# Expert, down and router weights arrive with the contracted side on the partitions

**Profile.** One profiled execution on the slowest core, in us unless ns is written; L12 is line 12 of the kernel. 1 busy time (PEld: TensorE's weight loads), 2 busy tenths in 40 slices (PEclk: granted clock), 3 DMA queues, 4 the chain that ended last, 5 costly groups with the idle time before them and its releaser, 6 DMA issues.

```text
span 1003.0 us, 18438 instructions
## 1 busy us (share of the span) xinstructions
PE 899.5 (90%) x6039; PEld 659.4 (66%) x6039; DVE 732.9 (73%) x1280; ACT 428.0 (43%) x703; POOL 401.2 (40%) x542
## 2 busy tenths in 40 slices
PE   4699999999886869999999999999998677788998
PEld 3355555565444658888888888888886455556775
DVE  6778787878884555899679967997677656676654
ACT  5166665656446223232323233333452233446553
POOL 7755454546125013323233333232486545644000
PEclk9599999999977879999999999999999889999999
DMA  6322222222102156323232323213444546530011
GB/s 188 102 91 74 89 75 85 79 82 85 52 2 66 31 119 159 111 62 108 65 104 63 106 67 106 64 63 103 147 110 126 112 104 149 114 81 3 1 42 42
DMA packets 70872, 86.04 MB, mean 86 GB/s; under 512 B 19690, under 2 KB 54794, under 8 KB 67738
## 3 DMA queue, kind: packets, MB, share of 16 engines
q1 hardware_dynamic: 66922, 82.76, 30.3%
q10 hardware_dynamic: 3888, 2.49, 0.9%
HBM read 68.60 MB, written 16.02 MB: 84 GB/s over the span
## 4 chain that ended last, share of the span: by engine, by line
PE 70%; DVE 10%; DMA 9%; POOL 5%; issue 3%; ACT 1%; SPq 1%; DVEq 0%; ACTq 0%; POOLq 0%
PE psum L1897 12%; PE psum L1899 12%; PE psum L1898 12%; PE psum L1830 6%; PE psum L2210 4%; PE psum L1816 4%; DMA Qst<-max_rows 4%; DVE row_max L1274 3%; PE psum L1788 3%; DMA Qg<-rows_m 3%; PE psum L2053 2%; PE psum L2182 2%; PE psum L2056 2%; PE psum L1803 2%; PE psum L1910 1%
## 5 line engine op out<-in xcount | busy, mean ns | idle before, releaser
L808 POOL TENSOR_TENSOR hid_lo<-hid,hid_hi 128x512 fp32r<-128x512 f32 x96 | 127.8, 1332 | 288.0 <-ACT hid_hi L1068 287.9
L1274 DVE TENSOR_REDUCE row_max<-psum 128x2 f32<-128x512 f32 x256 | 159.7, 683 | 25.4 <-PE psum L1788 24.9
L1897 PE MATMUL psum<-XT_hi,wgu_hi 128*128 128x512 f32 x384 | 154.9, 403 | 0.1
L1899 PE MATMUL psum<-XT_hi,wgu_lo 128*128 128x512 f32 x384 | 150.8, 393 | 0.0
L1898 PE MATMUL psum<-XT_lo,wgu_hi 128*128 128x512 f32 x384 | 150.4, 392 | 0.0
L999 ACT ACTIVATE probs<-psum 128x1024 f32<-128x1024 f32 x128 | 124.3, 1022 | 56.0 <-PE psum L1816 55.9
L1108 ACT ACTIVATE silu_g<-psum 128x512 f32<-128x512 f32 x96 | 57.5, 599 | 167.8 <-PE psum L1899 165.5
L1420 DVE TENSOR_TENSOR gated<-psum,silu_g 128x512 f32<-128x512 f32 x96 | 66.1, 689 | 79.0 <-PE psum L1899 58.4
L1788 PE MATMUL psum<-Kst,Qst 96*128 96x256 bf16 x512 | 93.3, 286 | 13.7 <-DMA Kst<-st_scratch 8.0
L1816 PE MATMUL psum<-Qst,Kst 128*128 128x256 bf16 x512 | 80.2, 282 | 14.4 <-DMA Qst<-max_rows 14.1
L1428 DVE TENSOR_TENSOR hid<-gated,share 128x512 f32<-128x512 f32 x96 | 80.3, 837 | 4.6 <-DMA share<-comb_scratch 4.6
(11 more groups left out here) (292 smaller groups left out, 1720.5 us busy)
## 6 DMA issues: line engine op xcount, KB each, us to landing
share<-comb_scratch SPq DMA_DIRECT2D x64, 192.0 KB, 3.0
share<-comb_scratch SPq DMA_DIRECT2D x64, 128.0 KB, 3.1
st_scratch<-parts SPq DMA_DIRECT2D x16, 384.0 KB, 2.7
share<-comb_scratch SPq DMA_DIRECT2D x64, 64.0 KB, 2.6
Qst<-st_scratch SPq DMA_DIRECT2D x16, 192.0 KB
Kst<-st_scratch SPq DMA_DIRECT2D x16, 192.0 KB
raw_gu<-_L_ffn_gate_up_proj_dram SPq DMA_DIRECT2D x32, 96.0 KB, 2.1
raw_d<-in_L_ffn_down_proj_dram SPq DMA_DIRECT2D x16, 192.0 KB, 2.9
```

The source lines that it names most:

```text
L808: nc.gpsimd.tensor_tensor(hid_lo[:, rs % 3, :], hid[:, rs % 2, :], hid_hi[:, rs % 3, :].bitcast(FP32), ALU.subtract).then_inc(hid_lo_done, 1)
L1274: nc.vector.tensor_reduce(row_max[:, h, :], front_bank(n + h).rearrange("p (t m) -> p t m", t=2), AX.X, ALU.max).then_inc(front_used, 1)
L1897: mm(out_ap, w_hi_ap, m_hi, start=first, stop=False)
L1899: return mm(out_ap, w_lo_ap, m_hi, start=False, stop=final)
```

**Old kernel.**

| | before |
|---|---|
| median of 3 runs | 1006.16 us |
| the profiled execution, its own time | 1004.84 us |
| its span in the profile | 1003.0 us |
| TensorE busy | 899.5 us (90%) |
| VectorE busy | 732.9 us (73%) |
| ScalarE busy | 428.0 us (43%) |
| GpSimd busy | 401.2 us (40%) |
| mean granted TensorE clock | 0.956 of full speed |

**Computes.**

```python
x = x + jnp.tanh(g_xattn[0]) * _L0_xattn_ref(_layernorm(x, axis=-1), ctx_2048, ctx_2048, ...)
x = x + jnp.tanh(g_ffn[0]) * _L0_ffn_ref(_layernorm(x, axis=-1), gate_weight, gate_up_proj, down_proj)
...
def _L0_ffn_ref(hidden_states, gate_weight, gate_up_proj, down_proj):
    x = hidden_states.reshape(-1, H)                       # (2048, 256)
    probs = softmax(x @ gate_weight.T, axis=-1)            # gate_weight (32, 256)
    ...                                                    # top 8, kept up to 0.8, renormalised
    def body(acc, params):                                 # one expert
        w_gu, w_d, ce = params                             # (192, 256), (256, 96), (2048,)
        g, u = jnp.split(x @ w_gu.T, 2, axis=-1)
        h = jax.nn.silu(g) * u
        return (acc + h @ w_d.T * ce[:, None], None)
    out, _ = jax.lax.scan(body, zeros, (gate_up_proj, down_proj, combine.T))
```

**Patch.** The host lays out three weights with the contracted side first. A period's weights then come in two transfers, each partition's data in one piece; ScalarE and VectorE read them from SBUF; TensorE's turns of them, the semaphores `w_psum` and `gate_psum` and the use of banks 4 and 5 for them go. The router's weights are loaded at the start of the kernel. The slot of raw weights is free when the low parts are done, where before it was when the turns were done.

```diff
+        gate_T = sb("gate_T", [128, 2, EXPERTS])
...
-        gate_nat = entry_sb("gate_nat", [EXPERTS, D])
...
-        raw_gu = tmp("raw_gu", [128, 2, 2, TILES, D])
-        raw_d = tmp("raw_d", [128, 2, 2, TILES * 128])
+        raw_gu = tmp("raw_gu", [128, 2, TILES, 4 * 128])
+        raw_d = tmp("raw_d", [128, 2, TILES, 2 * 128])
...
+            sp.dma_start(gate_T[:], gate_w).then_inc(gate_loaded, 16)     # among the loads at the start
...
             sp.wait_ge(front_used, LAST0)
-            sp.dma_start(gate_nat[:], gate_w).then_inc(gate_loaded, 16)
...
                 if rp >= 2:
-                    hold(sp, w_psum, p * 6 - 6)
-                for c, rows, e, i in SEGMENTS:
-                    for k in range(2):
-                        sp.dma_start(raw_gu[rows[0]:rows[1], slot, k, c, :],
-                                     gate_up_rows(gate_up, p, e, k * INTER + i, rows[1] - rows[0])).then_inc(raw_loaded, 16)
-                for k in range(2):
-                    sp.dma_start(raw_d[:, slot, k, :].rearrange("o (e i) -> o e i", e=4),
-                                 down_cols(down, p)[128 * k:128 * k + 128]).then_inc(raw_loaded, 16)
+                    hold(sp, w_lo, p * 6 - 6)
+                sp.dma_start(raw_gu[:, slot].rearrange("p c r -> p (c r)"), gate_up[p]).then_inc(raw_loaded, 16)
+                sp.dma_start(raw_d[:, slot].rearrange("p c r -> p (c r)"), down[p]).then_inc(raw_loaded, 16)
...
-            def w_high(p, slot, k, n):
-                act.wait_ge(w_psum, n + 1)
+            def w_high(p, slot, k):
+                if k == 0:
+                    act.wait_ge(raw_loaded, p * RAW_COUNT + RAW_COUNT)
                 c = k // 2
-                if k % 2 == 0:
-                    nc.scalar.copy(wgu_hi[:, slot, c].rearrange("p k r -> p (k r)"), bank(5)).then_inc(w_hi, 1)
-                else:
-                    nc.scalar.copy(wd_hi[:, slot, c].rearrange("p k r -> p (k r)"), psum[:, 5, 0:256]).then_inc(w_hi, 1)
+                hi, raw = ((wgu_hi, raw_gu), (wd_hi, raw_d))[k % 2]
+                nc.scalar.copy(hi[:, slot, c].rearrange("p k r -> p (k r)"), raw[:, slot, c]).then_inc(w_hi, 1)
...
                 c = k // 2                                                # w_low, VectorE
-                if k % 2 == 0:
-                    hi, lo, src = wgu_hi[:, slot, c], wgu_lo[:, slot, c], bank(5)
-                else:
-                    hi, lo, src = wd_hi[:, slot, c], wd_lo[:, slot, c], psum[:, 5, 0:256]
-                nc.vector.tensor_tensor(lo.rearrange("p k r -> p (k r)"), src,
-                                        hi.rearrange("p k r -> p (k r)").bitcast(FP32), ALU.subtract).then_inc(w_lo, 1)
+                hi, lo, raw = ((wgu_hi, wgu_lo, raw_gu), (wd_hi, wd_lo, raw_d))[k % 2]
+                nc.vector.tensor_tensor(lo[:, slot, c].rearrange("p k r -> p (k r)"), raw[:, slot, c],
+                                        hi[:, slot, c].rearrange("p k r -> p (k r)").bitcast(FP32), ALU.subtract).then_inc(w_lo, 1)
...
             pe.wait_ge(front_used, LAST0)
-            pe.wait_ge(gate_loaded, 16)
-            for k in range(2):
-                last = nc.tensor.transpose(psum[:, 4, ...], gate_nat[:, 128 * k:128 * k + 128], ident[0:EXPERTS, 0:EXPERTS])
-            last.then_inc(gate_psum, 1)
...
-            def write_weights(p, slot, k, n, rn):
-                if k == 0:
-                    pe.wait_ge(raw_loaded, p * RAW_COUNT + RAW_COUNT)
-                if rn >= 1:
-                    pe.wait_ge(w_lo, n)
-                ...
-                last.then_inc(w_psum, 1)
...
-                for k in EARLY_WEIGHTS[tt]:
-                    write_weights(0, 0, k, k, k)
...
-                    if i in PREP_STEPS and rp + 1 < PERIODS:
-                        k = PREP_STEPS.index(i)
-                        write_weights(p + 1, (rp + 1) % 2, k, p * 6 + (6 + k), 6)
...
-RAW_COUNT = 16 * (2 * len(SEGMENTS) + 2)
+RAW_COUNT = 16 * 2
...
+    v = inputs["L0_ffn_gate_up_proj"].reshape(PERIODS, 4, 2, INTER, D).transpose(0, 2, 1, 3, 4).reshape(PERIODS, 2, TILES, 128, 2, 128)
+    inputs["L0_ffn_gate_up_proj"] = v.transpose(0, 5, 2, 1, 4, 3).reshape(PERIODS, 128, TILES * 4 * 128)
+    v = inputs["L0_ffn_down_proj"].reshape(PERIODS, 4, D, INTER).transpose(0, 1, 3, 2).reshape(PERIODS, TILES, 128, D)
+    inputs["L0_ffn_down_proj"] = v.transpose(0, 2, 1, 3).reshape(PERIODS, 128, TILES * D)
+    inputs["L0_ffn_gate_weight"] = inputs["L0_ffn_gate_weight"].reshape(EXPERTS, 2, 128).transpose(2, 1, 0)
```

More of the change, by code:

```diff
@@ L309, in program @@
         moe_xn = sem("moe_xn"); xt_psum = sem("xt_psum"); xt_hi = sem("xt_hi"); xt_lo = sem("xt_lo")
-        gate_psum = sem("gate_psum"); gate_hi_s = sem("gate_hi_s"); gate_lo_s = sem("gate_lo_s")
+        gate_hi_s = sem("gate_hi_s"); gate_lo_s = sem("gate_lo_s")
         logits_ready = sem("logits_ready"); logits_read = sem("logits_read"); logits_back = sem("logits_back")
@@ L314, in program @@
         comb_stored = [sem(f"comb_stored{i}") for i in range(BLOCKS)]
-        w_psum = sem("w_psum"); w_hi = sem("w_hi"); w_lo = sem("w_lo")
+        w_hi = sem("w_hi"); w_lo = sem("w_lo")
         gate_ready = sem("gate_ready"); up_ready = sem("up_ready");
@@ L595, in _ @@
                     if p + 1 == PERIODS and i == 8:
-                        sp.wait_ge(w_psum, 6 * PERIODS)
+                        sp.wait_ge(w_lo, 6 * PERIODS)
                         for k in range(4):
@@ L1050, in _ @@
                 if tt == 0:
-                    act.wait_ge(gate_psum, 1)
+                    act.wait_ge(gate_loaded, 16)
                     act.wait_ge(moe_consts, 2)
-                    nc.scalar.copy(gate_hi[:, :, 0:EXPERTS], psum[:, 4, 0:2 * EXPERTS].rearrange("p (k e) -> p k e", k=2)).then_inc(gate_hi_s, 1)
+                    nc.scalar.copy(gate_hi[:, :, 0:EXPERTS], gate_T[:]).then_inc(gate_hi_s, 1)
                 for k in range(2):
@@ L1057, in _ @@
                 for k in EARLY_WEIGHTS[tt]:
-                    w_high(0, 0, k, k)
+                    w_high(0, 0, k)
             act.wait_ge(route_in, 1)
@@ L1118, in period @@
                             act.wait_ge(down_done, p * STEPS)
-                        w_high(p + 1, (rp + 1) % 2, k, p * 6 + (6 + k))
+                        w_high(p + 1, (rp + 1) % 2, k)
                     if rp + 1 == PERIODS:
@@ L1377, in w_low @@
                 c = k // 2
-                if k % 2 == 0:
-                    hi, lo, src = wgu_hi[:, slot, c], wgu_lo[:, slot, c], bank(5)
-                else:
-                    hi, lo, src = wd_hi[:, slot, c], wd_lo[:, slot, c], psum[:, 5, 0:256]
-                nc.vector.tensor_tensor(lo.rearrange("p k r -> p (k r)"), src,
-                                        hi.rearrange("p k r -> p (k r)").bitcast(FP32), ALU.subtract).then_inc(w_lo, 1)
+                hi, lo, raw = ((wgu_hi, wgu_lo, raw_gu), (wd_hi, wd_lo, raw_d))[k % 2]
+                nc.vector.tensor_tensor(lo[:, slot, c].rearrange("p k r -> p (k r)"), raw[:, slot, c],
+                                        hi[:, slot, c].rearrange("p k r -> p (k r)").bitcast(FP32), ALU.subtract).then_inc(w_lo, 1)
             dve.wait_ge(gate_hi_s, 1)
-            nc.vector.tensor_tensor(gate_lo[:, :, 0:EXPERTS], psum[:, 4, 0:2 * EXPERTS].rearrange("p (k e) -> p k e", k=2),
+            nc.vector.tensor_tensor(gate_lo[:, :, 0:EXPERTS], gate_T[:],
                                     gate_hi[:, :, 0:EXPERTS].bitcast(FP32), ALU.subtract).then_inc(gate_lo_s, 1)
@@ L1888, in _ @@
             pe.wait_ge(front_used, LAST0)
-            pe.wait_ge(gate_loaded, 16)
-            for k in range(2):
-                last = nc.tensor.transpose(psum[:, 4, EXPERTS * k:EXPERTS * k + EXPERTS], gate_nat[:, 128 * k:128 * k + 128],
-                                           ident[0:EXPERTS, 0:EXPERTS])
-            last.then_inc(gate_psum, 1)
             def three(out_ap, w_hi_ap, w_lo_ap, m_hi, m_lo, first, final):
@@ L2273 @@
     arrays, args = {}, []
+    inputs = {name: _np.asarray(inputs[name]) for name in _INS}
+    v = inputs["L0_ffn_gate_up_proj"].reshape(PERIODS, 4, 2, INTER, D).transpose(0, 2, 1, 3, 4).reshape(PERIODS, 2, TILES, 128, 2, 128)
[3 more added lines that the diff above has]
+    inputs["L0_ffn_gate_weight"] = inputs["L0_ffn_gate_weight"].reshape(EXPERTS, 2, 128).transpose(2, 1, 0)
     for name in _INS:
```

**Forecast.** The prediction took TensorE to bound the expert periods; 14 us from the periods and 9 us from the entry made 23 us, 1006 - 23 = 983 us, taken as 984 us, between 977 and 992 us.

**Effect.** New time over old: 0.9904, so faster.

The kernel takes 996.28 us (median of 5 runs, 993.19 to 997.85) against 1005.95 us before (median of 5 runs): a ratio of 0.9904, 95% interval 0.9879 to 0.9929. It is faster by 9.7 us where 22 were forecast, and it lies above the range of 977 to 992 us.

The account below looks back on a forecast made before the run.

Parts of the forecast that it names:

- The entry gives 9 us: In the entry before the experts: 2 us from the router, 6 from the third token block's logits, 1 from the last tiles.
- The router's transfer and turns: In the entry, right behind the front: a 1.65 us transfer and turns of about 0.4 us both go, giving 2 us.
- the six weight tiles that passed through three engines and one bank: In the entry: four tiles delay the third token block's logits product, 6 us counted; the last two give perhaps 1 us.
- A turn costs 0.11 us of TensorE's queue, 126 turns 14 us: In seven expert periods of 18 turns each: four turns cost 0.44 us, one 0.11 us, so removing them gives 14 us.
- Each turn that goes is worth what it takes from that queue, since VectorE has 39.3 us of work in 50: In the expert periods: TensorE, busy 50.00 of 50 us, sets the time; VectorE has 39.30 us, so removed turns count fully.
- Some may be lost to VectorE, which must do the same work in a shorter period: In the expert periods: VectorE's unchanged work or late first-period weights may cost some, so 984 us was taken, not 983.
- The rival, that TensorE's clock stays at its lower level for 55 us behind the shorter entry: In the periods: 120 products take 0.43 us, not 0.23, eating 24 us, giving 1008 us; slower had chance 0.03.

**Why the prediction was wrong in its size.**

The main cause: of the 23 us that the prediction summed up, the 14 us of the expert periods did not come, because VectorE's subtraction of the weights' low part now has both operands in SBUF and waits for GpSimd's rounding remainder (`hid_lo`, one instruction in each step), which made VectorE the limit of every second period. With the raw weights copied through PSUM by ScalarE, and TensorE's turns still gone, the kernel takes 983.2 us, against 996.3 us with the change as it stands and 1006 us before.

- *The entry gives 9 us.* Right in its sum: the experts' first `hid_lo` starts 9.1 us earlier, and 9.7 us earlier counted from the end of the front, which itself came 0.55 us later in that trace. Two terms were off and made up for each other by luck. The router's transfer and turns, counted at 2 us, gave 1.1 us; the six weight tiles that passed through three engines and one bank, counted at 7 us, gave 8.4 us. The logits product that stood behind four of them was that of the second block of tokens, not of the third, which changes nothing in the sum.
- *A turn costs 0.11 us of TensorE's queue, 126 turns 14 us.* Right in itself. With VectorE kept off the wait, the stretch of the seven periods shrinks from 357.1 to 342.6 us, by 14.5 us.
- *Each turn that goes is worth what it takes from that queue, since VectorE has 39.3 us of work in 50.* This is the step that failed, in two ways. The 39.3 us is from a stretch that lies across two kinds of periods: where the NF4 quantisation is heavy VectorE had 46.6 of 51.2 us, where it is light 36. And the work was taken as unchanged, though the change moves one operand of the subtraction from PSUM to SBUF. In the heavy periods VectorE is then busy for 51.5 us, 4.9 us more, of which the subtraction has 4.4; that is above the 49.0 us that TensorE's work shrank to, and they became longer, 52.8 us. The light ones fell to 49.8 us. Over all seven, a period takes 51.2 us in the mean, where it took 51.0 before.
- *Some may be lost to VectorE, which must do the same work in a shorter period.* The engine was named, at a price of 1 us, and the mechanism missed: the same work does fit, 46.5 us in periods of 49.0, when the subtraction reads PSUM.
- *The rival, that TensorE's clock stays at its lower level for 55 us behind the shorter entry.* It came, but small. At the first down products the granted clock was 0.50, the level of 1.2 GHz, where the kernel before had 1.00: some 13 products took 0.43 us and not 0.23, 13 x 0.2 = 2.6 us. The kernel before had been at 0.50 while TensorE turned the routing's result (355 to 365 us) and was back at 1.00 when the down products began; after the change it stood at 0.94 from 351 to 356 us, and was at 0.50 when TensorE had then waited 3.6 us for the first `hid_lo`. With the raw weights copied through PSUM the clock was at 0.59 from 358 to 362 us, six products were as slow, and the kernel still reached 983 us, so this does not decide.

That it is a wait and not a slow read is shown in three ways. Where the subtraction starts within a `hid_lo` that is under way, it takes longer by what is left of `hid_lo` less 0.13 us, whatever its size: 1.09 us with 1.22 us left, for 512 and for 256 elements a partition, and 0.75 us with 0.88 us left. Moved ahead of `hid_lo` with the same operands it is back at 678 and 410 ns, and the kernel at 991.8 us, because the NF4 addition meets `hid_lo` in its place (1.31 to 1.47 us). And with an operand in PSUM it takes 0.68 us in the midst of a `hid_lo`. What exactly the two instructions share, no run here shows. That TensorE had room is shown by 126 turns of the identity matrix put back on it, worth 14 us, which cost 5.5 us, and none of it in the periods of heavy quantisation (52.3 us with them, 52.8 without).

The Trainium skill, page "SBUF — State Buffer", section "Who interferes with whom", states that a VectorE instruction with two SBUF inputs contends with a GpSimd instruction that reads SBUF, as the second input comes through a read interface that the two share, and that one with at most one SBUF input, outside the 2-port modes, does not. The trace agrees with both: 1.50 us beside `hid_lo` with two inputs in SBUF against 0.41 free, and 0.68 us beside it with one in PSUM. Read against the diff's line that swaps `bank(5)` for `raw[:, slot, c]`, that rule puts the step that failed in doubt.

**What to carry to other kernels.**

When a change moves an operand of a VectorE instruction from PSUM to SBUF, look at what GpSimd does at that moment: a PSUM operand may be what kept the two apart. Before work is taken off the bounding engine, read the second engine's busy time period by period and not over a mean, and ask how far the period may shrink until that engine is the limit. Here VectorE's wait for GpSimd showed as 20 us more busy time and not as idle time, so compare the durations of the same instruction, free and overlapped.

**What the runs showed of the hardware.**

- The wait goes both ways: where VectorE's NF4 addition started first, `hid_lo` took 1.84 us in place of 1.29. Where a VectorE addition of 2.28 us and a subtraction behind it came first, `hid_lo` took 2.93 us and the subtraction its free 0.41.
- Four turns listed with 0.27 us each took 0.44 us of TensorE's queue. Without the 18 turns a period took 48.99 us in place of 51.23, 0.12 us a turn, so the distance between starts is the price, not the duration.
- Copying a tile to PSUM by ScalarE cost 0.59 us for 512 elements a partition and 0.38 us for 256, about 2 us more in a period in which ScalarE was busy for 16 us, and nothing on the path: TensorE stayed busy for all 48.99 us.
